# Small VectorE operations on two tensors, rewritten with column scalars

**Profiler page.** One profiled execution on the slowest core, in us unless ns is written; L12 is line 12 of the kernel. 1 busy time (PEld: TensorE's weight loads), 2 busy tenths in 40 slices (PEclk: granted clock), 3 DMA queues, 4 the chain that ended last, 5 costly groups with the idle time before them and its releaser, 6 DMA issues.

```text
span 127.7 us, 2972 instructions
## 1 busy us (share of the span) xinstructions
PE 117.3 (92%) x734; PEld 105.0 (82%) x734; DVE 112.1 (88%) x537; ACT 101.9 (80%) x340; POOL 93.3 (73%) x209
## 2 busy tenths in 40 slices
PE   4829979999999999999999999999999999989970
PEld 4717869899889989998889988998899889888950
DVE  0488898999999999999999999999999996979972
ACT  2235589889997999879997999799978999878800
POOL 6080218769986999689969899699869996776870
PEclk9975699999999999999999999999999999999999
DMA  3998000000020002000300020000200020002002
GB/s 49 371 291 195 0 3 0 5 0 5 13 70 0 8 0 82 0 0 3 87 3 0 0 79 4 8 0 5 82 0 0 5 82 0 3 0 73 17 0 82
DMA packets 8945, 5.18 MB, mean 41 GB/s; under 512 B 344, under 2 KB 8800, under 8 KB 8928
## 3 DMA queue, kind: packets, MB, share of 16 engines
q1 hardware_dynamic: 8624, 4.79, 13.3%
q10 hardware_dynamic: 304, 0.20, 1.1%
HBM read 2.89 MB, written 2.10 MB: 39 GB/s over the span
## 4 chain that ended last, share of the span: by engine, by line
PE 83%; DVE 7%; DMA 3%; POOL 2%; issue 1%; ACT 1%; DVEq 0%; POOLq 0%; ACTq 0%
PE ring L242 14%; PE attb L298 13%; PE ring L246 13%; PE ring L243 13%; PE score L282 6%; PE score L243 4%; PE score L246 4%; PE score L242 3%; PE ring L307 3%; DMA x_all<-in_x_dram 3%; PE ring L315 2%; PE attb L339 2%; PE ring L316 2%; PE ring L318 2%; DVE xn L698 1%
## 5 line engine op out<-in xcount | busy, mean ns | idle before, releaser
L894 ACT ACTIVATE ysc<-ring,gate 128x128 f32<-128x128 f32 x124 | 35.4, 375 | 2.0 <-PE ring L246 1.9
L242 PE MATMUL ring<-w_hi,xT_hi 128*128 128x512 f32 (+2 forms) x96 | 35.4, 369 | 0.2 <-DVE w_lo L485 0.2
L246 PE MATMUL ring<-w_hi,xT_lo 128*128 128x512 f32 (+2 forms) x96 | 33.0, 344 | 0.0
L243 PE MATMUL ring<-w_lo,xT_hi 128*128 128x512 f32 (+2 forms) x96 | 33.0, 344 | 0.0
L1083 POOL TENSOR_TENSOR ysc<-ysc 128x256 f32<-128x256 f32 x31 | 22.8, 735 | 8.2 <-ACT ysc L894 8.2
L298 PE MATMUL attb<-c_s,probT 128*128 128x128 f32 x160 | 23.4, 278 | 0.0
L298 PEld LDWEIGHTS attb<-c_s,probT 128*128 128x128 f32 x160 | 21.5, 192 | 1.0
L548 DVE SCALAR_TENSOR_TENSOR mix<-ring,gate,mix 128x128 f32<-128x128 f32 x64 | 21.9, 344 | 0.4
L242 PEld LDWEIGHTS ring<-w_hi,xT_hi 128*128 128x128 f32 x96 | 18.7, 194 | 3.0 <-issue 0.5
L243 PEld LDWEIGHTS ring<-w_lo,xT_hi 128*128 128x128 f32 x96 | 18.7, 195 | 1.6
L246 PEld LDWEIGHTS ring<-w_hi,xT_lo 128*128 128x128 f32 x96 | 18.6, 194 | 1.4
(11 more groups left out here) (108 smaller groups left out, 257.0 us busy)
## 6 DMA issues: line engine op xcount, KB each, us to landing
x_all<-in_x_dram SPq DMA_DIRECT2D x8, 256.0 KB, 5.8
out_dram<-o_s SPq DMA_DIRECT2D x7, 256.0 KB, 2.3
w_f<-in_w_stacked_dram SPq DMA_DIRECT2D x1, 580.0 KB, 4.9
wqk_s<-in_w_attention_dram ACTq DMA_DIRECT2D x1, 128.0 KB, 3.2
out_dram<-o_s SPq DMA_DIRECT2D x1, 128.0 KB, 1.8
out_dram<-o_s SPq DMA_DIRECT2D x2, 64.0 KB, 1.7
shapes_s<-in_shapes_dram ACTq DMA_DIRECT2D x1, 64.5 KB
be_s<-in_be_dram ACTq DMA_DIRECT2D x1, 4.0 KB
```

The costliest lines, as they stand in the source:

```text
L242: nc.tensor.matmul(dst, hi, w_h, start=True, stop=False)
L243: nc.tensor.matmul(dst, hi, w_l, start=False, stop=False)
L246: return nc.tensor.matmul(dst, lo, w_h, start=False, stop=True)
L894: last = nc.scalar.mul(ysc[:, t, e, :], bank(f"A{t}", b)[:, e * P:(e + 1) * P], gate[:, b % 2, t, e:e + 1])
```

**Starting point.**

| what | before |
|---|---|
| time, median of 2 runs | 130.43 us (130.19 to 130.67) |
| the profiled execution's own time | 129.56 us |
| its span in the trace | 127.7 us |
| TensorE (PE) busy | 117.3 us, 92% |
| VectorE (DVE) busy | 112.1 us, 88%, 537 instructions |
| ScalarE (ACT) busy | 101.9 us, 80% |
| GpSimd (POOL) busy | 93.3 us, 73% |
| chain that ended last | PE 83%, DVE 7%, DMA 3% |

**Computes.**

```python
xn = _layernorm(x, axis=-1)
# attention: q, k, v from xn
attn = jnp.einsum('bqe,bke->bqk', q, k)
attn = attn * jnp.tril(jnp.ones((T, T)))
attn = softmax(attn / sqrt(T), axis=-1)
a = jnp.einsum('bqk,bke->bqe', attn, v)
# experts: the two best gates of eight, divided by their sum
gates = softmax(xf @ Wg, axis=-1)
top_g, top_i = jax.lax.top_k(gates, 2)
top_g = top_g / jnp.sum(top_g, axis=-1, keepdims=True)
...
y = jnp.einsum('td,edh->eth', xf, We) + be[:, None, :]
return x + a + jnp.einsum('et,eth->th', dispatch, y)
```

**Modification.** The sum of pairs of token sums is dropped, and three operations build the sums over later tiles, with one or two of the sums as column scalars (one value for each partition). `tot` is computed tile by tile from `em`, a constant and the exponentials' row sums `rs`; its first three columns no longer wait for the last tile's exponential. The gate differences and the gates are computed tile by tile, each with a column scalar. GpSimd no longer fills `masked_keys` (four fills) and `xs` (one).

```diff
 def gate_below(b):
-    nc.vector.tensor_tensor(below[:], kept[:, :, 0:E], top8[:, :, 0:1].to_broadcast([P, NT, E]),
-                            ALU.subtract).then_inc(S["below_ready"], 1)
+    for t in range(NT):
+        last = nc.vector.tensor_scalar(below[:, t, :], kept[:, t, 0:E], top8[:, t, 0:1], None, ALU.subtract)
+    last.then_inc(S["below_ready"], 1)
 def gate_out(b):
-    nc.vector.tensor_tensor(gate[:, b % 2, :, :], gexp[:], grec[:].unsqueeze(2).to_broadcast([P, NT, E]),
-                            ALU.mult).then_inc(S["gate_ready"], 1)
+    for t in range(NT):
+        last = nc.vector.tensor_scalar(gate[:, b % 2, t, :], gexp[:, t, :], grec[:, t:t + 1], None, ALU.mult)
+    last.then_inc(S["gate_ready"], 1)
 def softmax_sum(b):
-    dve.wait_ge(S["exp_done"], b * NT + NT)
+    dve.wait_ge(S["exp_done"], b * NT + NT - 1)
...
-    cnt["tot0", b] = chain.mark(nc.vector.tensor_tensor(tot[:, b % 2, :], em[:, b % 2, :], masked_keys[:],
-                                                        ALU.mult))
+    for t in range(NT - 1):
+        nc.vector.tensor_scalar(tot[:, b % 2, t:t + 1], em[:, b % 2, t:t + 1], float(T - (t + 1) * P),
+                                rs[:, b % 2, t:t + 1], ALU.mult, ALU.add)
 def softmax_tot(b):
-    chain.need(cnt["tot0", b])
-    nc.vector.tensor_tensor(tot[:, b % 2, :], tot[:, b % 2, :], rs[:, b % 2, :], ALU.add).then_inc(S["tot_ready"], 1)
+    dve.wait_ge(S["exp_done"], b * NT + NT)
+    nc.vector.tensor_scalar(tot[:, b % 2, NT - 1:NT], em[:, b % 2, NT - 1:NT], 0.0, rs[:, b % 2, NT - 1:NT],
+                            ALU.mult, ALU.add).then_inc(S["tot_ready"], 1)
-def token_sums_pairs(b):
-    dve.wait_ge(S["xsum_ready"], b + 1)
-    nc.vector.tensor_tensor(xs2[:], xs[:, 0:NT - 1], xs[:, 1:NT], ALU.add).then_inc(S["xs2_ready"], 1)
 def token_sums_later(b):
-    dve.wait_ge(S["xs2_ready"], b + 1)
+    dve.wait_ge(S["xsum_ready"], b + 1)
...
-    nc.vector.tensor_tensor(x_sums[:, 0:NT - 1, 0:G_ROW], xs2[:].unsqueeze(2).to_broadcast([P, NT - 1, G_ROW]),
-                            xs[:, 2:NT + 1].unsqueeze(2).to_broadcast([P, NT - 1, G_ROW]), ALU.add
-                            ).then_inc(S["sums_ready"], 1)
+    wide = [P, G_ROW]
+    nc.vector.tensor_scalar(x_sums[:, 2, 0:G_ROW], xs[:, 2:3].to_broadcast(wide), 1.0, None, ALU.mult)
+    nc.vector.tensor_scalar(x_sums[:, 1, 0:G_ROW], xs[:, 1:2].to_broadcast(wide), xs[:, 2:3], None, ALU.add)
+    nc.vector.tensor_scalar(x_sums[:, 0, 0:G_ROW], xs[:, 0:1].to_broadcast(wide), xs[:, 1:2], xs[:, 2:3],
+                            ALU.add, ALU.add).then_inc(S["sums_ready"], 1)
```

More of the change, by code:

```diff
@@ L112, in build @@
         causal = sb("causal", [P, NT * P])
-        xs = sb("xs", [P, NT + 1])
-        xs2 = sb("xs2", [P, NT - 1])
+        xs = sb("xs", [P, NT - 1])
         x_sums = sb("x_sums", [P, NT, ROWS])
@@ L129, in build @@
         mx, nmx, em, rs, tot, rinv = (sb(n, [P, 2, NT]) for n in ("mx", "nmx", "em", "rs", "tot", "rinv"))
-        masked_keys = sb("masked_keys", [P, NT])
         gate_tot = sb("gate_tot", [P, NT, E])
@@ L159, in build @@
             wc_ready wcl_ready xt_late_done xh_late_ready rstd0_ready wa_ready wb_ready wla_ready wlb_ready
-            ah_ready beh_ready xsum_ready xs2_ready sums_ready stored1 dve_chain pool_chain ident_ready consts_ready low_ready"""
+            ah_ready beh_ready xsum_ready sums_ready stored1 dve_chain pool_chain ident_ready consts_ready low_ready"""
         S = {n: sem(n) for n in names.split()}
@@ L657, in token_sums, with token_sums_later @@
                 nc.vector.tensor_reduce(xs[:, 0:NT - 1], tiles, AX_X, ALU.add).then_inc(S["xsum_ready"], 1)
-            def token_sums_pairs(b):
+            def token_sums_later(b):
                 dve.wait_ge(S["xsum_ready"], b + 1)
-                nc.vector.tensor_tensor(xs2[:], xs[:, 0:NT - 1], xs[:, 1:NT], ALU.add).then_inc(S["xs2_ready"], 1)
-            def token_sums_later(b):
-                dve.wait_ge(S["xs2_ready"], b + 1)
                 if b > 0:
                     dve.wait_ge(S["sv_done"], b)
-                nc.vector.tensor_tensor(x_sums[:, 0:NT - 1, 0:G_ROW], xs2[:].unsqueeze(2).to_broadcast([P, NT - 1, G_ROW]),
-                                        xs[:, 2:NT + 1].unsqueeze(2).to_broadcast([P, NT - 1, G_ROW]), ALU.add
-                                        ).then_inc(S["sums_ready"], 1)
+                wide = [P, G_ROW]
[3 more added lines that the diff above has]
+                                        ALU.add, ALU.add).then_inc(S["sums_ready"], 1)
             def weights_lo(b):
@@ L711, in _ @@
             normal_stats(1, 0)
-            token_sums_pairs(0)
             normal_stats(1, 1)
@@ L745, in _ @@
                 negate_max(n - 1, 2)
-                token_sums_pairs(n)
                 normal_stats(n + 1, 0)
@@ L788, in _ @@
             mix_b(B - 2, 1, 0)
-            token_sums_pairs(B - 1)
             mix_b(B - 2, 1, 1)
@@ L1121, in _ @@
             nc.gpsimd.memset(half[:], -0.5)
-            nc.gpsimd.memset(masked_keys[:, 0:1], float(T - P))
-            for t in range(1, NT):
-                nc.gpsimd.memset(masked_keys[:, t:t + 1], float(T - (t + 1) * P))
             chain.need(cleared)
@@ L1128, in _ @@
             nc.gpsimd.memset(top8[:, :, E:E + 2], LOW)
-            nc.gpsimd.memset(xs[:], 0.0)
             nc.gpsimd.memset(x_sums[:], 0.0)
```

**Predicted.** TensorE, busy all 13.60 us of a period, bounds the loop; VectorE's 217 + 5 + 382 + 286 - 617, about 0.27 us more, or 0.4 less with overlap, fits its 0.43 idle: 130.2 us, range 129.4 to 131.1.

**Outcome.** The kernel now needs 5.4% more time.

The changed kernel takes 136.05 us (median of 11 runs, 135.23 to 137.25) against 129.57 us (10 runs of the kernel before, 128.4 to 131.28, on the same chip): a ratio of 1.054, 95% interval 1.049 to 1.059. It is slower by 5.4%, far outside the forecast range.

What follows compares the result with a forecast made beforehand.

Steps and rivals of the forecast that it cites:

- A column operation costs at most 143 ns, and back to back they overlap: VectorE's new column operations: at most 143 ns each alone, as the negated maximum; overlap expected to make the period's sum smaller.
- the full price: 143 ns for every column operation on VectorE, without overlap: about 0.27 us more per period.
- the discount: Overlap of back-to-back VectorE operations: nearer to 0.4 us less per period instead of about 0.27 us more.
- Either way it fits within the 0.43 us of idle time: Steady loop: VectorE's change, 0.27 us more or 0.4 less, fits its idle time per period; TensorE neither gains nor waits.
- At the ends a few tenths go either way: Outside the steady loop, at the kernel's start and end: a few tenths of a us more or less.
- The rival, that the gate differences wait: Eight-column gate differences on VectorE wait some 0.47 us each; 0.35 us in each of six periods, 132.5 us; slower-by-over-2% chance 0.08.
- The operations on two tensors did wait: VectorE's sum of pairs, 146 ns fastest and 617 median, waits for something; dropping it saves a median 617 ns per period.

**Why the prediction was wrong.**

**The main cause.** The gate differences and the gates became four column operations each, and that is the loss: with these two steps alone put back as one two-tensor operation each, the changed kernel took 129.2 us, 1.004 times the kernel before on the same chip, where the whole change took 136.05 us, 1.054 times. They add 1.05 us a period to VectorE (differences 0.38 to 0.99 us, gates 0.10 to 0.54), the rest of the change gives 0.12 back, and the loop's period goes from 13.60 to 14.37 us because VectorE had only about 0.2 us a period to spare. The larger part is the differences: with them alone put back the kernel took 130.14 us, a ratio of 1.010 where the whole change has 1.054.

**"A column operation costs at most 143 ns, and back to back they overlap": the step that failed first.** The 143 ns are those of the negated maximum, which has a constant and reads no column. The single lines of the token sums in the changed kernel (ns shortest/median/longest) show what columns add:

```profile
L667 DVE TENSOR_SCALAR x_sums<-xs x8: 150/376/435, 11.6 to 110.0; 128x3 f32<-128x3 f32 x8
...
L668 DVE TENSOR_SCALAR x_sums<-xs x8: 214/216/785, 11.7 to 110.3; 128x3 f32<-128x3 f32 x8
...
L669 DVE TENSOR_SCALAR x_sums<-xs x8: 275/276/281, 11.8 to 111.0; 128x3 f32<-128x3 f32 x8
```

The first has no column, the second one, the third two: at the fastest 150, 214 and 275 ns, so 61 to 64 ns for each. That time is not hidden behind the neighbour. Four gate operations take 0.54 us with the column, about 0.135 from start to start, and 0.30 us, about 0.075, with a constant in its place; one operation on two tensors for the same 32 columns takes 0.10. Replacing the columns of the eight gate operations by constants brought the whole kernel from 1.054 times the kernel before to 1.020 (131.45 us). The Trainium skill, Perfetto Trace Analysis, Optimizing Scalar/DVE Operations, states an overhead of about 60 ns for each VectorE operation on SBUF and advises to group work into larger operations; the 0.075 us between starts without a column agree with that roughly, and the column comes on top.

The forecast reckoned 0.27 us a period more at the full price and expected 0.4 less, for overlap. VectorE's timeline holds 0.93 more. The full price of 143 ns was close to what a gate with its column keeps for itself, 0.135 us; what failed there is the discount, for the column takes up what the overlap would give. The operations that were replaced overlapped as well: the gates' 190 ns took only 0.10 us of the timeline. By terms, the full price against the timeline: differences +0.22, measured +0.61; gates +0.38, measured +0.44; token sums -0.33, measured -0.11; key sums +0.01, measured -0.01. The differences missed most, and mostly by waiting, as shown below. The token sums gave back less because the first of the new operations waits in its turn: 376 ns at the median against 150 at the fastest.

**"Either way it fits within the 0.43 us of idle time", and TensorE does not wait: the step that failed second.** At least half of VectorE's idle time between operations was not slack. Fifteen useless operations added to the kernel before, eight behind the gate differences and seven behind the gates, raised VectorE's busy time by 0.64 us a period and the period by 0.64 too, and the kernel by 3.4%. In the changed kernel 0.97 us of busy time became 0.77 us of period, so some 0.2 us were absorbed; with the differences put back 0.34 became 0.13, and with constants for the columns 0.45 became 0.26, again some 0.2. How much idle time can be used depended on where the work was put. TensorE had been busy for all of 13.60 us, and VectorE, whose mix empties the PSUM banks that TensorE refills, was only just behind it; in the changed kernel TensorE's weight loads waited 1.1 us in the period shown for that mix. Two engines were close to their limit, and a share of 13.17 in 13.60 hid that.

**"At the ends a few tenths go either way": too small as well.** The start took 1.4 us more and the end 1.7, which is 3.1 of the 7.5 us by which the span grew. With the gate differences and the gates put back the time was 1.004 times that before, so this part hangs on them too; what makes it up was not taken apart.

**The rival, that the gate differences wait: right in kind, wrong in its sizes.** The forecast gave the eight-column differences 0.47 us of wait each, took off 0.7 us saved elsewhere and 0.43 of idle time, and came to 132.5 us, with a chance of 0.08 for a kernel slower by over 2%. The wait is there, but not at that size on each; the rest of the change saved nothing (gates +0.44 us, sums -0.12), and only some 0.2 us were absorbed. In the changed kernel GpSimd ran this beside the differences (start, us):

```profile
72.71 0.47 POOL L1086 TENSOR_TENSOR ffn<-ysc,mix 128x128 f32<-128x128 f32 x1
73.14 0.23 POOL L1098 TENSOR_TENSOR gate_tot<-gate,tot 128x32 f32<-128x32 f32 x1
73.33 0.20 POOL L1101 TENSOR_TENSOR lhs_rows<-em,ones 128x6 fp32r<-128x6 f32 x1
73.49 0.32 POOL L1104 TENSOR_TENSOR lhs_rows<-gate_tot,ones 128x64 fp32r<-128x64 f32 x1
```

and the differences, one by one:

```profile
72.76 0.44 DVE L511 TENSOR_SCALAR below<-kept,top 128x8 f32<-128x8 f32 x1
73.12 0.28 DVE L511 TENSOR_SCALAR below<-kept,top 128x8 f32<-128x8 f32 x1
73.32 0.24 DVE L511 TENSOR_SCALAR below<-kept,top 128x8 f32<-128x8 f32 x1
73.47 0.37 DVE L511 TENSOR_SCALAR below<-kept,top 128x8 f32<-128x8 f32 x1
```

Each ends 0.02 to 0.03 us after one of GpSimd's operations (73.20 after 73.18, 73.40 after 73.37, 73.56 after 73.53, 73.84 after 73.81). Over the whole run the longest difference took 507 ns against 217 at the fastest. In the first sequence GpSimd does nothing between 16.4 and 19.5 us, and the four differences take what the gates take, from 16.77 to the next operation at 17.31:

```profile
16.77 0.63 DVE L511 TENSOR_SCALAR below<-kept,top 128x8 f32<-128x8 f32 x4
17.31 0.68 DVE L483 TENSOR_TENSOR w_lo<-w_f,w_hi 128x512 fp32r<-128x512 f32 x1
```

The same place in the kernel before:

```profile
16.99 0.20 DVE L512 TENSOR_TENSOR below<-kept,top 128x32 f32<-128x32 f32 x1
17.10 0.69 DVE L485 TENSOR_TENSOR w_lo<-w_f,w_hi 128x512 fp32r<-128x512 f32 x1
```

The differences thus take 0.54 us with GpSimd idle and 0.99 with it at work, 0.45 of wait. The one operation before took 0.11 and 0.38 at the same two places, 0.27 of wait. So of the 1.05 us, 0.18 are more waiting and 0.87 are the operations themselves. This split is read from the traces; no run took GpSimd's work away. The Trainium skill, SBUF — State Buffer, SBUF: two separate sides, says that VectorE and GpSimd share a pair of ports as an exclusive lock for a whole instruction, where VectorE's operation runs in a two-port mode, or has two inputs in SBUF beside a GpSimd operation that reads SBUF. Differences that end 0.02 to 0.03 us after GpSimd's operations agree with it; no run here shows in which mode they ran.

**What was right.** The operations on two tensors did wait (617 ns at the median against 146 for the pairs of token sums), and dropping one paid: token sums and key sums together are 0.12 us a period cheaper. They were merely the smaller part of the change. The remaining 0.4% with both gate steps put back does not show in the loop, whose period was 13.61 us there, and was not followed further.

**What to carry to other kernels.**

Before splitting one operation into several with column scalars, read the price from an operation that reads a column, from its start to its neighbour's start: here 0.135 us for each of four, against 0.10 for the one that they replaced. Column scalars paid here only in the token sums, by 0.11 us, where an operation with a long wait was dropped. And when an engine is busy for 97% of a period, treat it as a limit beside the busiest one; a few added operations that do nothing show whether its gaps are slack at the place where they are added.

**What the runs showed of the hardware that was not expected.**

A column scalar costs VectorE 61 to 64 ns each in operations of 128x3, two of them twice that, and it shows in the spacing of the gates' operations of 128x8 (0.135 against 0.075 us).

Operations on one tensor can wait for GpSimd as those on two do; this is read from the times at which they end. The token sums of 128x3 took up to 785 ns against 214, that one at 110.31 us, ending at 111.10 where a GpSimd operation that began at 110.33 ended at 111.07. Key sums of 128x1 took 194 to 207 ns in all 32 cases, also beside GpSimd's work. Why three columns wait and one does not was not tried.
